# C1 with its rows halved, C2 in quarters of the array, and more of the set-up on ScalarE

### What is the reference?

```python
e  = stack([tbl_f[ids[:, f]] for f in range(26)], axis=1)   # (1024, 26, 32)
x1 = einsum('bik,bjk,hij->bhk', e, e, W1) + b1      # CIN layer 1, e is (1024, 26, 32)
x2 = einsum('bik,bjk,hij->bhk', x1, e, W2) + b2     # CIN layer 2
z  = sum over k of concat([x1, x2], axis=1)         # (1024, 256)
h  = concat([z, dense_ctx], axis=1)                 # (1024, 272)
h  = maximum(h @ W_top1 + b_top1, 0)                # 512
h  = maximum(h @ W_top2 + b_top2, 0)                # 256
y  = h @ W_top3                                     # (1024, 1)
```

### Which lines change?

- C1: each matmul over 128 rows becomes two over 64 rows (two samples each), with the same 74 columns of weights and 36 instead of 72 moving columns. BD keeps only two sample blocks per row half.
- C2: each matmul becomes four, over 64 rows and 64 columns of the array each (the two halves of P's columns overlap by four, so the output has 128 rows instead of 124), with 54 moving columns instead of 108. The two row halves write different banks.
- C1 and C2 share five banks. A span of 8 sample groups fills a pair of banks; the evictions stay 8 of 288 and 8 of 432 columns a tile.
- CS is there twice (even and odd tiles); Tc shares the place of the odd one.
- The second MLP layer of the tile before stands between C1 and C2. The dense part of the first layer for its second half stands after the Z part.
- `linear_terms` and the diagonal copies of `fold` run on ScalarE, between the evictions of M.
- The first six one-hot matrices are made before the sums of W1; each hot table has its own semaphores and is loaded in two pieces; the small vectors are loaded before W1; 8 one-hot steps run before the first M and 4 after each (6 and 2 before).

```diff
-HOT_AHEAD = 6
+HOT_AHEAD = 8
+HOT_FIRST = 6
+HOT_PER_M = 4
...
-        BD = [sb("BD0", [128, NB, Q, L2])[:], sb("BD1", [128, NB, Q, L2])[:]]
+        BD = [sb("BD0", [128, NB, 2, L2])[:], sb("BD1", [128, NB, 2, L2])[:]]
...
+        CS_EVEN = sb("CS_EVEN", [128, CSLOTS, TILE])
+        CS_ODD = sb("CS_ODD", [128, CSLOTS, TILE])
+        Tc = CS_ODD[:, 0:SLOTS, :]
+        CS = [CS_EVEN, CS_ODD]
...
-        pC2 = [bank("pC2a"), bank("pC2b")]
-        pC1 = [bank("pC1a"), bank("pC1b"), bank("pC1c")]
+        pC = [bank(f"pC{b}") for b in range(5)]
...
+            def hot_table(o):
+                sp.dma_start(IDS_HOT[:, o], hot_ids[o:o + 1].broadcast_to([128, B])).then_inc(hot_ids_loaded[o], 16)
+                rows = tables[o].rearrange("(p c) k -> p c k", c=HOT_CHUNKS)
+                sp.dma_start(TABLE[0:TABLE_SPLIT, o], rows[0:TABLE_SPLIT]).then_inc(table_loaded[o], 16)
+                sp.dma_start(TABLE[TABLE_SPLIT:HOT_ROWS, o], rows[TABLE_SPLIT:HOT_ROWS]).then_inc(table_loaded[o], 16)
+            hot_table(0)
+            sp.dma_start(cols[:], vectors).then_inc(rows_loaded, 16)
             sp.dma_start(W1raw, cw1).then_inc(w1_loaded, 16)
...
-                nc.vector.tensor_copy(Tc[:, 0:F, G2_PAIRS], M[:, :, MB])
...
-                        last = nc.vector.tensor_copy(t_view(y, y, y + 1, r, n),
-                                                     m_view(y * MW + at(u, y), (1, 1), (step_i(u), n)))
...
+                dve.wait_ge(diagonal_out, F)
...
-            linear_terms()
...
+            def evict(t, s, layer):
+                at_l, n_l, rows = ((C1_AT, L1, G1_ROWS), (0, L2, C2_ROWS))[layer - 1]
...
+                    u = QUADS * (layer - 1) + j
+                    act.wait_ge(c_done, GROUPS * t + u + 1)
+                    nc.scalar.copy(by_sample[:, j % 2, SPAN * (j // 2):SPAN * (j // 2 + 1)],
+                                   c_bank(u)[0:rows, 0:2 * SPAN * n_l].rearrange("p (i q l) -> p i q l", q=Q // 2, l=n_l)
+                                   ).then_inc(c_out, 1)
...
+            def steady(t, s):
+                evict(t, s, 1)
+                mlp2(t - 1)
+                evict(t, s, 2)
+                mlp3(t - 1)
...
+            def diagonal(y):
+                act.wait_ge(pre_out, y + 1)
+                nc.scalar.copy(Tc[:, y, C2_PAIRS:C2_PAIRS + 1], M[:, y, MB:MW])
+                for u, v in parts(first(y), y + 1):
+                    last = nc.scalar.copy(t_view(y, y, y + 1, CROW[y] + u - first(y), v - u),
+                                          m_view(y * MW + at(u, y), (1, 1), (step_i(u), v - u)))
+                last.then_inc(diagonal_out, 1)
+            def m_linear_diagonal(lo, hi):
+                for l in range(lo, hi):
+                    empty(l, l + 1)
+                    if l == 0:
+                        act.wait_ge(cleared, 3)
+                    for y in range(4 * l, min(4 * l + 4, F)):
+                        linear_terms(y)
+                    if l > 0:
+                        diagonal(l - 1)
...
+                        pe.wait_ge(linear_out, LINEAR)
...
+                        pe.wait_ge(table_loaded[o], 32)
...
-            def tile(n, s, begin):
-                t = 2 * n + s
-                pe.wait_ge(bd_ready, t + 1)
+            def cube(t, s, layer, begin=False):
+                ready, at_l, n_l = ((bd_ready, T, L1), (p_ready, 0, L2))[layer - 1]
+                parts_of_p = (((0, G1_ROWS),),
+                              ((G1_ROWS, G1_ROWS + 64), (G1_ROWS + LOW_HALF, PCOLS)))[layer - 1]
+                pe.wait_ge(ready, t + 1)
                 for i in range(NB):
-                    j = i // QUAD
-                    if i % QUAD == 0 and not (begin and s == 0 and j < len(pC1)):
-                        pe.wait_ge(c1_out, QUADS * t + j + 1 - before(pC1, j))
-                    at1 = Q * L1 * (i % QUAD)
-                    mm = nc.tensor.matmul(c_bank(pC1, j)[0:G1_ROWS, at1:at1 + Q * L1].rearrange("p (q l) -> p q l", l=L1),
-                                          P[s][:, i, 0:G1_ROWS], BD[s][:, i, :, T:L2], start=True, stop=True)
-                    if i % QUAD == QUAD - 1:
-                        mm.then_inc(c1_done, 1)
-                pe.wait_ge(p_ready, t + 1)
-                for i in range(NB):
-                    j = i // QUAD
-                    if i % QUAD == 0 and not (begin and s == 0 and j < len(pC2)):
-                        pe.wait_ge(c2_out, QUADS * t + j + 1 - before(pC2, j))
-                    at2 = Q * L2 * (i % QUAD)
-                    mm = nc.tensor.matmul(c_bank(pC2, j)[0:G2_ROWS, at2:at2 + Q * L2].rearrange("p (q l) -> p q l", l=L2),
-                                          P[s][:, i, G1_ROWS:PCOLS], BD[s][:, i, :, :], start=True, stop=True)
-                    if i % QUAD == QUAD - 1:
-                        mm.then_inc(c2_done, 1)
+                    u = QUADS * (layer - 1) + 2 * (i // SPAN)
+                    if i % SPAN == 0:
+                        if not (begin and u < 4):
+                            pe.wait_ge(c_out, emptied_before(t, u) if u == 0 else emptied_before(t, u + 1))
+                        pe.sem_inc(spans_begun, 1)
+                    at_i = 2 * n_l * (i % SPAN)
+                    for half, (c0, c1) in enumerate(parts_of_p):
+                        for r in range(2):
+                            rows = slice(64 * r, 64 * r + 64)
+                            mm = nc.tensor.matmul(
+                                c_bank(u + r)[64 * half:64 * half + c1 - c0, at_i:at_i + 2 * n_l
+                                              ].rearrange("p (q l) -> p q l", l=n_l),
+                                P[s][rows, i, c0:c1], BD[s][rows, i, :, at_l:L2], start=True, stop=True)
+                            if i % SPAN == SPAN - 1 and half == len(parts_of_p) - 1:
+                                mm.then_inc(c_done, 1)
...
-                pe.wait_ge(c1_out, QUADS * (t + 1))
-                for c in range(N1 // 128):
-                    mm1(c, A1d, densT[:, bass.ds(t * TILE, TILE)], start=(c % 2 == 0), stop=False)
-                pe.wait_ge(c2_out, QUADS * (t + 1))
+                return nc.tensor.matmul(H1[c], w[:, 128 * c:128 * (c + 1)], moving, skip_group_check=True, **flags)
+            def z_and_mlp1(t, s, begin=False):
+                pe.wait_ge(c_out, GROUPS * (t + 1))
+                dense = densT[:, bass.ds(t * TILE, TILE)]
+                for c in range(2):
+                    mm1(c, A1d, dense, start=(c == 0), stop=False)
                 for l in range(F):
-                    z_mm(1, l, CS[0:G2_ROWS, l, :], start=(l == 0), stop=False)
-                z_mm(0, ONES2, CS[0:G2_PAIRS, ONES2, :], start=True, stop=False)
+                    z_mm(1, l, CS[s][0:C2_ROWS, l, :], start=(l == 0), stop=False)
...
+                    if c0 == 2:
+                        for c in (c0, c0 + 1):
+                            last = mm1(c, A1d, dense, start=False, stop=True)
...
-            for l in range(F // 2):
+            for l in range(HOT_MS):
                 fill(l, l + 1)
-                hot(HOT_AHEAD + 2 * l, HOT_AHEAD + 2 * l + 2)
-            fill(F // 2, N_PREP1)
+                hot(HOT_AHEAD + HOT_PER_M * l, HOT_AHEAD + HOT_PER_M * (l + 1))
+            fill(HOT_MS, N_PREP1)
             pe.wait_ge(pre_out, N_PREP1)
-            tile(0, 0, True)
+            cube(0, 0, 1, begin=True)
+            cube(0, 0, 2, begin=True)
...
+            def steady(t, s):
+                cube(t, s, 1)
+                mlp2(t - 1)
+                cube(t, s, 2)
+                mlp3(t - 1)
+                z_and_mlp1(t, s)
```

More of the change, by code:

```diff
@@ L68 @@
 PCOLS = G1_ROWS + G2_ROWS
+SECOND = 19
+LOW_HALF = ROW[SECOND]
+C2_GAP = 64 - LOW_HALF
+assert 0 <= C2_GAP and G2_ROWS - LOW_HALF == 64
+C2_PAIRS = G2_PAIRS + C2_GAP
+C2_ROWS = G2_ROWS + C2_GAP
+CROW = [r + (C2_GAP if y >= SECOND else 0) for y, r in enumerate(ROW)]
+SPAN = 8
 L2 = F + 1
@@ L95 @@
 HOT_BUFFERS = 6
-HOT_AHEAD = 6
+HOT_AHEAD = 8
+HOT_FIRST = 6
+HOT_PER_M = 4
+HOT_MS = (HOT_STEPS - HOT_AHEAD) // HOT_PER_M
+HOT_LAST = [(HOT_CHUNKS * min(2 * g + 2, HOT) - HOT_AHEAD) // HOT_PER_M for g in range((HOT + 1) // 2)]
+TABLE_SPLIT = 112
 X_STEPS = len(CHUNKS) + 1
@@ L193, in tower_kernel, with c_bank, emptied_before @@
         Y = W2T[0:1, 0:B // H, :].rearrange("p l h -> p (l h)")
-        pC2 = [bank("pC2a"), bank("pC2b")]
-        pC1 = [bank("pC1a"), bank("pC1b"), bank("pC1c")]
+        pC = [bank(f"pC{b}") for b in range(5)]
         pX, pY, pZ = bank("pX"), bank("pY"), bank("pZ")
-        Z = [pC1[0][:, 0:TILE], pZ[:, 0:TILE]]
-        H1 = [pX, pX, pC1[1], pC1[1]]
+        Z = [pY[:, 2 * TILE:3 * TILE], pZ[:, 0:TILE]]
+        H1 = [pX[:, 0:TILE], pX[:, TILE:2 * TILE], pZ[:, 0:TILE], pZ[:, TILE:2 * TILE]]
         H2 = [pY[:, 0:TILE], pX[:, 0:TILE]]
         Y_ROW = pY[0:1, TILE:2 * TILE]
[L206 to L211, removed]
+        GROUPS = 2 * QUADS
+        def c_bank(u):
+            return pC[u % len(pC)]
```

(109 more changed lines are left out.)

76 lines of the change are left out of this document (31 added, 45 removed).

### Where does the old version spend its time?

One profiled execution on the slowest core, in us unless ns is written; L12 is line 12 of the kernel. 1 busy time (PEld: TensorE's weight loads), 2 busy tenths in 40 slices (PEclk: granted clock), 3 DMA queues, 4 the chain that ended last, 5 costly groups with the idle time before them and its releaser, 6 DMA issues.

```text
span 293.0 us, 6152 instructions
## 1 busy us (share of the span) xinstructions
PE 258.0 (88%) x2313; PEld 221.3 (76%) x2313; DVE 165.7 (57%) x697; ACT 148.9 (51%) x242; POOL 179.6 (61%) x182
## 2 busy tenths in 40 slices
PE   0099999895058999999999999999999999999997
PEld 0043334495058998999899899989998998999895
DVE  0398746999999997963467255907390936000000
ACT  8603326696024188238706832880595178238703
POOL 5777777777877377777777777777777760000000
PEclk9999999999558999999999999999999999999999
DMA  5893010032031004312600430061044004201400
GB/s 91 227 265 123 13 15 12 13 69 47 9 97 16 4 16 112 91 13 60 145 13 16 100 102 13 17 168 28 12 90 111 13 13 105 70 0 39 135 0 1
DMA packets 28965, 18.19 MB, mean 62 GB/s; under 512 B 4108, under 2 KB 27520, under 8 KB 28949
## 3 DMA queue, kind: packets, MB, share of 16 engines
q1 hardware_dynamic: 23316, 15.08, 19.4%
q0 software_dynamic: 5632, 2.89, 6.5%
HBM read 12.84 MB, written 5.12 MB: 61 GB/s over the span
## 4 chain that ended last, share of the span: by engine, by line
PE 73%; DVE 12%; ACT 8%; DMA 3%; issue 2%; SPq 1%; DVEq 0%
PE pZ L667 21%; PE pC2a L661 10%; ACT CS L555 7%; PE pX L671 5%; PE pC1b L651 4%; PE pC1a L651 4%; PE pC1b L671 4%; DMA cols<-in_vectors 3%; PE pY L635 3%; PE pZ L635 3%; PE pY L714 3%; PE pC1c L651 3%; PE pX L714 2%; PE pC2b L661 2%; DVE P L486 2%
## 5 line engine op out<-in xcount | busy, mean ns | idle before, releaser
L344 POOL DMA_INDIRECT E<-in_tbl,ids_now x132 | 133.8, 1014 | 45.3 <-issue 39.9
L344 POOL DMA_INDIRECT E<-in_tbl,ids_all x44 | 45.1, 1024 | 15.1 <-issue 13.1
L667 PE MATMUL pZ<-CS,arena 124*128 124x128 f32 x416 | 48.6, 277 | 0.0
L667 PEld LDWEIGHTS pZ<-CS,arena 124*128 124x128 f32 x416 | 47.1, 192 | 1.0
L555 ACT COPY CS<-pC2a 124x432 f32<-124x432 f32 x32 | 29.0, 906 | 9.6 <-PE pC2a L661 9.6
L486 DVE TENSOR_TENSOR P<-XT 128x32 f32<-128x32 f32 (+6 forms) x104 | 33.3, 394 | 0.1
L486 DVE TENSOR_TENSOR arena<-arena 128x32 f32<-128x32 f32 (+6 forms) x104 | 33.2, 392 | 0.1
L563 ACT ACTIVATE arena<-pC1a,kb 128x128 f32<-128x128 f32 x8 | 2.9, 367 | 58.1 <-PE pC1a L667 58.1
L555 ACT COPY CS<-pC2b 124x432 f32<-124x432 f32 x32 | 29.1, 910 | 0.0
L382 DVE TENSOR_SCALAR P<-CS,row_no 125x1024 f32<-125x1024 int16 x32 | 22.1, 750 | 3.6 <-issue 3.6
L469 DVE STREAM_TRANSPOSE arena<-E 128x320 f32<-128x320 f32 (+1 forms) x12 | 7.5, 626 | 28.8 <-DMA E<-in_tbl,ids_now 28.6
(11 more groups left out here) (109 smaller groups left out, 470.7 us busy)
## 6 DMA issues: line engine op xcount, KB each, us to landing
packed<-CS SPq DMA_DIRECT2D x8, 510.0 KB
arena<-packed SPq DMA_DIRECT2D x8, 448.0 KB
E<-in_tbl,ids_now POOLq DMA_INDIRECT x132, 2.5
A<-in_w_top SPq DMA_DIRECT2D x2, 512.0 KB
CS<-in_hot_ids SPq DMA_DIRECT2D x4, 250.0 KB
W2T<-in_cw SPq DMA_DIRECT2D x2, 448.0 KB, 14.4
W2T<-in_cw SPq DMA_DIRECT2D x2, 384.0 KB, 11.8
E<-in_tbl,ids_all POOLq DMA_INDIRECT x44, 3.6
```

Source lines behind the costliest of these rows:

```text
L344: nc.gpsimd.indirect_dma_start(out=E[:, s, f - HOT, :], out_offset=None, in_=tables[f], in_offset=bass.IndirectOffsetOnAxis(ap=i.bitcast(U ...
L667: return nc.tensor.matmul(Z[d], TW[0:moving.shape[0], slot, :], moving, **flags)
```

### How fast was the old version?

| What | us |
|---|---|
| Time, median of 3 (294.65 to 294.68) | 294.66 |
| Profiled execution, its time / its span | 294.85 / 293.0 |
| TensorE (PE) busy | 258.0 (88%) |
| ScalarE (ACT) busy | 148.9 (51%) |
| VectorE (DVE) busy | 165.7 (57%) |
| GpSimd (POOL) busy | 179.6 (61%) |
| C1 eviction, 74x288, one of 8 a tile | 0.663 |
| Tile 3 (start of each on PE): C2, third layer, Z, second layer of MLP, next C1 | 162.20, 170.38, 172.00, 182.42, 184.30 |
| First C1 matmul of tile 0; first copy of `linear_terms` (L401); first of `fold` (L421) | 57.63; 61.27; 65.00 |
| First transpose of Tc into PSUM | 83.94 |
| Granted TensorE clock, 65 to 80 us and 80 to 96 us; from 96 us on | 0.75 and 0.71; 1.00 |

### What was expected?

TensorE was taken to bound the kernel from the first hot lookup on. 294.7 us less 10 (set-up) and 5 (C1, C2 and the second layer) gave 279.7 us, range 271.5 to 291.

### Did it help?

Change in run time: +0.38%.

The changed kernel takes 296.15 us (median of 20, 293.27 to 297.8) where the kernel before, timed beside it, takes 294.71 us (median of 20). The ratio is 1.0038, with a 95% interval of 1.0023 to 1.0053: slower by 0.4%. The profiled execution took 296.88 us with a span of 295.0 us. I had forecast 279.7 us.

What follows compares the result with a forecast made beforehand.

Steps and rivals of the forecast that it cites:

- the term for C1, C2 and the second layer: In each tile, overlapping small matmuls outrun ScalarE, whose evictions then pace C1 and C2: 6 us in all, taken as 5.
- The sum for a tile: C1, C2 and second layer take 14.6 us against 14.2 + 1.8; with exposed dense matmuls (0.5 us), 0.9 us less a tile.
- C1 in halves: In C1, matmuls on row halves, if they overlap like the hot ones on column quarters, outrun ScalarE's evictions of 0.66 us each.
- The set-up: Before Z of tile 0: earlier lookups, work taken off VectorE and less idling of TensorE, together 10 us gained.
- The start: Hot lookups need only the first table and ids, but ScalarE's added copies hold M: 3 us gained.
- where I had 5.7: In the set-up, `linear_terms` leaves VectorE (3.7 us) and `fold` loses an estimated 2 us of copies.
- `fold` itself: In the set-up, `fold` loses an estimated 2 us of copies.
- the 1 expected: In the set-up, less idling of TensorE before the transposes keeps its clock up: 1 us gained.
- The gathers: GpSimd gathers until about 240 us; tile 7 can't start C1 before about 244, so up to 19 us of gain passes.
- The rival: Small matmuls issue no faster than 62.5 ns a record: C2 16 us a tile, C1 8, end near 365 us; slower 0.14.

### Why was the prediction wrong?

**Main cause.** The change doubles TensorE's instructions, from 492 to 1,004 a tile (each matmul or weight-load record of the profile counted as one), and its loop body of two tiles (2,008) no longer stays in the engine: it is fetched again on each pass, and the fetch doesn't keep up with small matmuls. The instruction queue moved 0.62 MB instead of 0.16; in tiles 4 and 6, behind the loop's jump, TensorE stood without work for over 3 us and then ran C1 and the second layer at half clock, 17.5 us more than in undisturbed tiles. In each of these four gaps TensorE went on 1.2 to 1.8 us after a packet of instructions had landed. With C2 alone put back to one matmul for each four samples (1,240 instructions in the body, 0.20 MB) the kernel took 276.1 us instead of 296.2, without such a stall; that edit takes away TensorE's waits for ScalarE in C2 as well, which cost their own share (below). With C1 and C2 both whole and tiny matmuls added up to the same number of instructions, the fetches (0.62 MB) and the stall (1.69 us) came back, so it is the number that does it and not the halves and quarters. The Trainium skill, in "Runtime: NRT & Kernel Launch", section "Instruction fetch mechanics", gives TensorE room for 2,048 instructions, refilled in blocks of 256, and says that a jump stalls when its target lies outside the current window of two blocks. The trace agrees that such a jump stalls (1.7 to 2.1 us), but neither size fits the runs, and the measurement decides: bodies of 984 and 1,240 matmul and weight-load records stayed, bodies of 1,752 and 2,008 did not (waits and branches come on top and are not counted). The same section calls the cost of fetching straight code mostly hidden. Here it is not: with the loop written out TensorE still stood for 2.6 to 3.2 us in four tiles, and the kernel took 291.2 us.

**The step that failed** is the term for C1, C2 and the second layer: a gain of 6 us from the smaller matmuls, taken as 5 in case they issued too slowly. It was a loss of 19.5 us: from the Z of tile 0 to that of tile 7 the changed kernel takes 204.4 us instead of 184.9. I asked how fast small matmuls issue, not where their instructions come from.

**The sum for a tile** (0.9 us less than 26.4 us) was about right where nothing disturbs it: 25.6 to 25.9 us in tiles whose clock held, and 14.6 us from C1 to Z as forecast. The reason was right for C2: with its matmuls faster than ScalarE, ScalarE's copies set the pace. The Trainium skill, in "TensorEngine Tiling (Array Packing)", section "PSUM Bottleneck", says that tiling doesn't speed up the emptying of PSUM, which may then become the limit. The trace agrees, with TensorE waiting 0.2 to 0.3 us for ScalarE between spans of C2 and about 1 us before Z. But these waits had a price that the sum lacks: the granted clock fell, and Z took 7.63 instead of 6.00 us in five tiles, 8.2 us in all, more than the 0.3 to 0.6 us a tile that the quarters save. With the waits filled by idle matmuls Z took 6.0 us in every tile, and the kernel 291.3 us. That filling is no net gain in a tile without a stall (26.3 to 27.2 us), since the fillers take 2.6 us a tile; what the kernel won stands mostly in the two stalled tiles. The waits also don't lower the clock each time: with the loop written out, Z of tile 1 took 6.0 us behind such waits.

**C1 in halves** was expected to outrun C1 whole. It did not: 4.46 us against 4.49. The moving columns halve, the 74 columns of weights don't. That the weight loads set C1's pace is argued from this, not shown by a run.

**The set-up** was mis-sized: 10 us expected, 19.8 measured. Three parts. The start was put at 3 us because ScalarE's added copies were to hold up M; the first C1 came 9.5 us earlier (48.1 instead of 57.6), since these copies start only 0.1 us apart and the lookups start 8.8 us earlier. From the first C1 to the first transpose it takes 16.9 instead of 26.3 us, 9.4 less where I had 5.7, as VectorE ends the products of tile 0 earlier too. `fold` itself lost 2.0 us, as expected. From the first transpose to Z it is 8.0 instead of 8.9 us, 0.9 for the 1 expected, but hardly by the clock, which fell here too: the first five groups of transposes run at half clock (0.85 us each) where it was six, and about half of the 0.9 us is a dense matmul that the new order puts behind Z. That this number came true is partly luck.

**The gathers** were said to hardly bind. In the changed kernel they don't, as TensorE is late. Once the stalls are gone they do in one tile: it grows by 5.6 us with C1 and C2 both whole, of which 2.7 are C1's wait and the rest mostly a low clock behind it, and by 5.5 us with C2 alone whole, where the wait is only 0.65 us.

**The rival** of a slow issue, 62.5 ns a record, was wrong: C1 runs at 4.46 / 128 = 35 ns and C2 at 18 ns a record. The kernel came out slower than forecast nevertheless, by another way.

Together, against the profiled execution of the kernel with only C2 put back: 17.5 us (stalls and the half clock behind them) + 8.2 us (clock in Z) - 5.5 us (gathers and the clock behind them, only there) - 3.5 us (a start of Z later by 0.4 and seven tiles longer by 0.45) = 16.7 us; measured 296.9 - 280.2 = 16.7 us. That execution was the longest of its kernel; the medians are 20.0 us apart. The others ended 3 to 6 us earlier, perhaps because the gathers bound less in them, but there is no trace of them. How the 17.5 us divide between the fetch and the clock that it drags down was not measured by itself.

### What carries over to other kernels?

Count the instructions of a loop body before splitting matmuls: the bytes of the instruction queue on the profile's page tell whether the body stays in the engine, and "issue" in the chain behind a jump is a sign that it doesn't. Splitting matmuls until TensorE was faster than the engine that empties its banks bought at most 0.6 us a tile here, and the waits it made could lower the clock of what followed. When a change of several parts comes out even, put back one part at a time; here a gain of 20 us in the set-up hid a loss of 20 us in the tiles.

### What was not expected of the hardware?

- A loop body of 1,240 TensorE instructions is fetched once (12 packets, 0.20 MB); with 1,752 it is fetched on each pass (34 packets, 0.56 MB), and TensorE stands 1.7 us and more at each jump. After a packet of instructions had landed it took another 1.2 to 1.8 us until a stalled TensorE went on.
- Straight code ran dry as well: stalls of 2.6 to 3.2 us in four tiles of 1,004 instructions each.
- Matmuls of 74 columns of weights alternating with matmuls of 1 column took 0.40 to 0.57 us a pair, against 0.14 us for the first alone; the kernel so padded took 563.8 us.
- Behind waits of 0.2 to 1.2 us in C2 and before Z, Z took 7.63 us in five tiles, with a mean granted clock of 0.86 from the start of Z in tile 1 to that tile's end; with 2.6 us of filler a tile Z took 6.0 us in all eight.
